# Storing the residual and gate table in the stage between two attentions, on SyncE's queue

## The chip, the cores and the metric

The kernel runs on one core of a Trainium2 chip. The metric is the device time of one execution in microseconds (us). A core has TensorE (PE, matmuls and transposes), VectorE (DVE), ScalarE (ACT), GpSimd (POOL) and SyncE (SP), each with its own instruction stream, and 16 transfer (DMA) engines that all streams share. SyncE here does nothing but issue transfers and wait.

## The reference, cut to what matters

A small diffusion-style transformer of two blocks on x of shape 16 x 512 x 256 (batches B = 16, tokens T = 512, channels C = 256). Each block has a modulation from a condition vector and a gate per batch and channel. The second block is what matters here:

```
x = x + ga * causal_attention(modulated layernorm(x))     # first attention
h = layernorm(x) * (1 + cb) + sb                          # the source of the experts' layer
a = full_attention(h)                                     # second attention
x1 = layernorm(h + a @ Wo + bo)                           # and each token picks one of 4 experts
x = x + gb * layernorm(x1 + expert(x1))                   # needs x and gb again, token by token
```

The last line works on tokens sorted by expert. So x and the gate gb have to lie in DRAM as a table, one row per token, from which rows are gathered: 256 floats of x and 256 floats of gb. The gate depends on the batch alone, so that in the table the same 256 floats are written 512 times for each batch. This table is `residual_dram` (8192 rows of 2 KB).

## The kernel before

`build` runs stages one after the other, with a barrier between each two: setup, retention, channel mix, rotary and projections, first attention (`attention_phase` with causal true), the stage between the attentions (`output_and_qkv_phase`, called the middle stage below), second attention (`attention_phase`, full), routing, and experts. The activations x stay in SBUF from the first to the last (`k.x`, 16 batches of 4 x 256 floats in each of 128 partitions), and the middle stage is the last that changes them.

**Attention** (`attention_phase`). 16 batches, each in 4 groups of 4 heads. For each group TensorE makes scores by queries (L1154) from which VectorE takes row maxima (L1301), two groups ahead; the maxima are transposed (L1166), split in two bf16 rows `mrow` (L1258, L1305) and put by two small transfers on SyncE's queue (L1101) into two extra rows of the query stack `qs`. One group later the scores by keys (L1175) use them, so that the maximum is subtracted by the matmul; ScalarE takes the exponential (L1243) and TensorE multiplies by the values (L1186). SyncE issues, per group, first the two maxima rows, then the 12 loads of stacks for the batch after next (L1087), once per batch the store of the outputs (L1116) and a load of values (L1096). Its stream is in program order: each group begins with a wait for `mrow_done`. GpSimd spreads the values into `vp` (L1360, four pieces in the middle of a batch) and, in the second attention, calls `store_residual` at the end of its own program for a batch: one transfer of x (512 KB from SBUF, L1349) and one of the gate from `mrows_dram` with the row repeated 512 times (512 KB from DRAM to DRAM, L1351). At the end of the stage it waits for all of them.

**Middle stage** (`output_and_qkv_phase`). 16 batches. TensorE transposes the attention outputs `att` (L201), projects them (L1510); VectorE multiplies by the gate and adds to x (L1624, L1627) and takes the layer norm; the result is transposed again, scaled to `hT` and projected to values (L1525) and to queries and keys (L1534). ScalarE, VectorE and GpSimd split the latter into three bf16 parts (L1591, L1648, L1681). Projections of one batch run beside the output projection of the batch three ahead. SyncE's loop issues for each batch, in this order: the store of the source (L1458, 512 KB), the loads of gate (L1446, 128 KB) and attention outputs (L1447, 512 KB) for the batch four ahead once VectorE has multiplied by the previous gate, two modulation rows (L1453, 128 KB each), the store of values (L1462, 512 KB), and after the last split the store of parts (L1465, 1536 KB). `att` has one buffer, the values, parts, source and modulation have two. The last four batches' stores of values and parts come one after the other behind the loop.

Of the kernel before, what the change touches and what calls it, by code (L numbers as in the profile page):

```python
# [5 lines left out]
F32 = mybir.dt.float32  # L6
# [4 lines left out]
P = 128  # L11
C = 256
CB = C // P
T = 512
J = T // P
# [964 lines left out]
def attention_phase(nc, k, tag, causal):  # L980

    with ExitStack() as ctx:
        sb = lambda n, s, t=F32: ctx.enter_context(nc.sbuf_tensor(f"{tag}_{n}", s, t))
        sem = lambda n: nc.alloc_semaphore(f"{tag}_{n}")
        ps = lambda n, s: ctx.enter_context(nc.psum_tensor(f"{tag}_{n}", s, F32))
        B = k.B
        half_B = B // 2
        GR = NH // G4
        U = GR * J
# [33 lines left out]
        select_done, row_mask_set = sem("select_done"), sem("row_mask_set")  # L1023
        evac_done, oT_done, rec_done, att_done = sem("evac_done"), sem("oT_done"), sem("rec_done"), sem("att_done")
        att_stored = sem("att_stored")
        residual_stored = sem("residual_stored")
        block = ctx.enter_context(nc.Block())
        weights_ready = select_done if causal else exp_done

# [27 lines left out]
        def moved(b, i, p, g, by):  # L1057

            over, group = divmod(g + by, GR)
            return b + over, i + (p + over) // 2, (p + over) % 2, group  # L1060
# [282 lines left out]

        @block.gpsimd
        def _(pool):
            def store_residual(b):

                rows = k.residual_dram[bass.ds(b * T, T)]
                nc.gpsimd.dma_start(rows[:, 0:C].rearrange("(j p) c -> p j c", p=P), k.x[:, bass.ds(b * J, J), :]  # L1349
                                    ).then_inc(residual_stored, 16)  # L1350
                nc.gpsimd.dma_start(rows[:, C:2 * C], k.mrows_dram[3, b].partition_broadcast(T)  # L1351
                                    ).then_inc(residual_stored, 16)

            def expand_v(b, i, p, j):
                if j == 0:
                    pool.wait_ge(v_loaded[p], 16 * (i + 1))
                    if not (isinstance(b, int) and b < 2):
                        pool.wait_ge(pv_done, U * (b - 1))
                heads = vd[p][:, j, :].rearrange("p (h e) -> p h e", e=HD)
                nc.gpsimd.tensor_tensor(vp[p][:, j, :, 0:HD], heads, one[:].unsqueeze(2).to_broadcast([P, NH, HD]),  # L1360
                                        ALU.mult).then_inc(v_exp, 1)

            def drop_later_keys(b, u, pr):

                kt = u % J
                pool.wait_ge(exp_done, 2 * U * b + 2 * u + pr + 1)
                block = pT[:, u % 2, 2 * pr:2 * pr + 2, kt * P:(kt + 1) * P]
                nc.gpsimd.affine_select(block, block, pattern=[[0, 2], [1, P]], compare_op=ALU.is_ge, fill=0.0, base=0,  # L1368
                                        channel_multiplier=-1).then_inc(select_done, 1)

            def step(b, i, p, last=False):
                for u in range(U):
                    if causal:
                        for pr in range(2):
                            drop_later_keys(b, u, pr)
                    if U // 2 <= u < U // 2 + J and not last:
                        b1, i1, p1, _ = moved(b, i, p, 0, GR)
                        expand_v(b1, i1, p1, u - U // 2)
                    if u == U - 1 and not causal:
                        store_residual(b)  # L1380

            for p in range(2):
                nc.gpsimd.memset(vp[p][:, :, :, HD:VW], 1.0)
            nc.gpsimd.memset(one[:], 1.0).then_inc(ones_done, 1)
            pool.wait_ge(ones_done, 1)

            for p in range(2):
                nc.gpsimd.memset(ks[p][KS:KX, :, :], 1.0).then_inc(k_ones, 1)
                pool.wait_ge(k_ones, p + 1)
            for j in range(J):  # L1390
                expand_v(0, 0, 0, j)
            for b in range(B):
                step(b, b // 2, b % 2, last=(b == B - 1))
            if not causal:
                pool.wait_ge(residual_stored, 32 * B)


def output_and_qkv_phase(nc, k, d):


    with ExitStack() as ctx:
        sb = lambda n, s, t=F32: ctx.enter_context(nc.sbuf_tensor("mid_" + n, s, t))
        sem = lambda n: nc.alloc_semaphore("mid_" + n)
        ps = lambda n, s: ctx.enter_context(nc.psum_tensor("mid_" + n, s, F32))
        B = k.B
# [21 lines left out]
        v_done, vb_done = sem("v_done"), sem("vb_done")  # L1427
        smod_loaded = [sem(f"smod_loaded{i}") for i in range(2)]
        src_scaled, src_done = sem("src_scaled"), sem("src_done")
        src_stored = [sem(f"src_stored{i}") for i in range(2)]  # L1430
        v_stored = [sem(f"v_stored{i}") for i in range(2)]
        parts_stored = [sem(f"parts_stored{i}") for i in range(2)]
# [4 lines left out]
        @block.sync  # L1437
        def _(sp):
            for ap, name in ((wo, "w_out"), (wq, "Wq"), (wk, "Wk"), (wv, "Wv")):
                sp.dma_start(ap[:], d[name].rearrange("(k p) n -> p k n", p=P)).then_inc(weights, 16)  # L1440
            sp.dma_start(bv[:], d["rows"][ROWS.index("bv")].partition_broadcast(P)).then_inc(weights, 16)

            def load(b):
                if not (isinstance(b, int) and b == 0):
                    sp.wait_ge(yg_done, b)
                sp.dma_start(gate[:], k.mrows_dram[2, b].partition_broadcast(P)).then_inc(gate_loaded, 16)  # L1446
                sp.dma_start(att[:], k.att_dram[b]).then_inc(att_loaded, 16)  # L1447

            def load_modulation(b, p):
                if not (isinstance(b, int) and b < 2):  # L1450
                    sp.wait_ge(src_done, b - 1)
                for n, row in enumerate((4, 5)):
                    sp.dma_start(smod[p][:, n, :], k.mrows_dram[row, b].partition_broadcast(P)  # L1453
                                 ).then_inc(smod_loaded[p], 16)

            def store_source(b, p):
                sp.wait_ge(src_done, b + 1)
                sp.dma_start(k.src_dram[b], src[p][:]).then_inc(src_stored[p], 16)  # L1458

            def store(b, p):  # L1460
                sp.wait_ge(vb_done, b + 1)
                sp.dma_start(k.v_dram[b], v[p][:]).then_inc(v_stored[p], 16)  # L1462
                sp.wait_ge(mid_done, NB * b + NB)
                sp.wait_ge(lo_done, NB * b + NB)
                sp.dma_start(k.parts_dram[b].rearrange("s n p t -> p s n t"), parts[p][:]).then_inc(parts_stored[p], 16)  # L1465

            load(0)
            load_modulation(0, 0)
            load_modulation(1, 1)
            load(1)  # L1470
            load(2)
            load_modulation(2, 0)
            store_source(0, 0)
            load(3)
            with sp.Fori(0, rounds - 2) as i:
                for p in range(2):
                    store_source(2 * i + p + 1, 1 - p)
                    load(2 * i + p + 4)
                    load_modulation(2 * i + p + 3, 1 - p)
                    store(2 * i + p, p)  # L1480
            store_source(B - 3, 1)
            load_modulation(B - 1, 1)
            store_source(B - 2, 0)
            store_source(B - 1, 1)
            store(B - 4, 0)
            store(B - 3, 1)
            store(B - 2, 0)
            store(B - 1, 1)
            for p in range(2):
                sp.wait_ge(v_stored[p], 16 * rounds)  # L1490
                sp.wait_ge(src_stored[p], 16 * rounds)
                sp.wait_ge(parts_stored[p], 16 * rounds)

        @block.tensor
        def _(pe):
# [856 lines left out]
def cleared(nc):  # L2352

    return nc.cleanup_on_exit()


def build(nc, d, out, B, upto="all"):
    k = Core()
    k.B = B
    with ExitStack() as ctx:  # L2360
# [29 lines left out]
        if upto not in "AB":  # L2390
            with cleared(nc):
                rotary_qkv_phase(nc, k, d)
            with cleared(nc):
                attention_phase(nc, k, "causal", True)
            with cleared(nc):
                output_and_qkv_phase(nc, k, d)
        if upto == "all":
            k.residual_dram = nc.dram_tensor("residual_dram", (B * T, 2 * C), F32, kind="Internal").ap()
            with cleared(nc):
                attention_phase(nc, k, "full", False)  # L2400
            k.CAP = B * T + PAIR
            k.ROWS_ALL = NE * k.CAP + PAIR
            k.NT = B * T // PAIR + NE - 1
            k.rows_dram = nc.dram_tensor("rows_dram", (k.ROWS_ALL, ROW), F32, kind="Internal").ap()
            k.next_row = sb("next_row", [P, NE])
            k.moe_w2 = sb("moe_w2", [P, NE, FB, C])
            k.moe_loaded = ctx.enter_context(nc.semaphore("moe_loaded"))
            with cleared(nc):
                route_phase(nc, k, d)
            with cleared(nc):  # L2410
                expert_phase(nc, k, d, out.rearrange("n p c -> (n p) c"))
            return
# [64 lines left out]
```

## Time and profile before

| | us |
|---|---|
| median of 3 runs | 3626.1 |
| the runs | 3614.4, 3626.1, 3626.9 |
| the profiled execution | 3614.9 |
| its span | 3613.1 |

| stage, in the profiled execution | from us | to us |
|---|---|---|
| first attention | 1101 | 1715 |
| middle stage | 1715 | 2041 |
| second attention | 2041 | 2893 |
| routing and experts | 2893 | 3613 |

Times in the rows are microseconds from the start of the span. A row of the timeline has its start, its duration, engine, line, operation, what it writes and reads, a count (merged rows), and in brackets the idle time before it and what ended that. SPq and POOLq are the issuing of transfers on the queues of SyncE and GpSimd. A row of the windows has the stretch and its length, the busy time of PE, PEld (weight loads), DVE, ACT and POOL, then the granted clock of TensorE as a share of full speed, the mean busy share of the 16 transfer engines and what they moved in GB/s.

### The profile page before, as it was taken

The numbers are of one execution on the slowest core, as the hardware profiler recorded it, in microseconds if no ns is written. First come the engines' busy times: TensorE is split into PE (matmuls) and PEld (weight loads), VectorE is DVE, ScalarE is ACT, GpSimd is POOL, SyncE is SP. The second block draws the span as 40 slices with busy tenths as digits, with TensorE's granted clock in tenths as the row PEclk, the third lists the DMA queues.
The fourth block names the chain that finished last, engine by engine and source line by source line (L and its number), as shares of the span: only waits on it lengthen the run. The fifth ranks groups of instructions, "written<-read, shape, count | busy, mean of one in ns | idle before, by whom it ended". The sixth has DMA issues, their size and how long they took to land. (4 is left out here: it accounts for less than half of the span.)

```text
span 3613.1 us, 59818 instructions
## 1 busy us (share of the span) xinstructions
PE 3256.2 (90%) x17316; PEld 1907.2 (53%) x17317; DVE 2330.0 (64%) x5701; ACT 1628.0 (45%) x2465; POOL 1418.9 (39%) x1752
## 2 busy tenths in 40 slices
PE   4999999698996999998799699999999975799998
PEld 3566666575662444444566223333333254688887
DVE  2465564576885888986466488898888667222322
ACT  0323322453553666666244266666666622233332
POOL 0345445344774444443366400000000057355555
PEclk7999999899996999999899799999999988899999
DMA  2000000001447343331366654434443154444442
GB/s 91 15 22 22 15 22 3 16 12 43 153 149 146 120 119 119 119 119 52 122 213 204 152 126 109 102 98 105 108 104 95 36 204 137 164 142 143 148 141 75
DMA packets 273643, 369.21 MB, mean 102 GB/s; under 512 B 45186, under 2 KB 230642, under 8 KB 273522
## 3 DMA queue, kind: packets, MB, share of 16 engines
q1 hardware_dynamic: 253042, 314.17, 27.4%
q0 software_dynamic: 16640, 50.48, 6.4%
q10 hardware_dynamic: 3840, 3.15, 0.7%
q8 instruction: 51, 0.84, 0.1%
q14 instruction: 70, 0.57, 0.1%
HBM read 249.17 MB, written 128.18 MB: 104 GB/s over the span
## 5 line engine op out<-in xcount | busy, mean ns | idle before, releaser
L1301 DVE TENSOR_REDUCE full_mx<-full_psS 128x1 f32<-128x512 f32 x1024 | 660.6, 686 | 128.5 <-PE full_psS L1154 126.8
L1243 ACT ACTIVATE full_pT<-full_psT 128x1024 f32<-128x1024 f32 x512 | 497.1, 1021 | 256.9 <-PE full_psT L1175 251.7
L1243 ACT ACTIVATE causal_pT<-causal_psT 128x1024 f32<-128x1024 f32 (+3 forms) x512 | 338.7, 709 | 216.1 <-PE causal_psT L1175 215.6
L1154 PE MATMUL full_psS<-full_ks,full_qs 96*128 96x512 bf16 x1024 | 363.2, 397 | 20.8 <-DMA full_ks<-parts_dram 18.9
L1368 POOL TENSOR_SCALAR_AFFINE_SELECT causal_pT<-causal_pT 128x256 f32<-128x256 f32 x512 | 205.9, 408 | 348.6 <-ACT causal_pT L1243 343.1
L1175 PE MATMUL full_psT<-full_qs,full_ks 98*128 98x512 bf16 x1024 | 313.2, 388 | 32.8 <-DMA full_qs<-full_mrow 32.4
L1301 DVE TENSOR_REDUCE causal_mx<-causal_psS 128x1 f32<-128x384 f32 (+1 forms) x512 | 301.0, 618 | 6.4 <-PE causal_psS L1158 4.0
L1360 POOL TENSOR_TENSOR full_vp<-full_vd,full_one 128x256 f32<-128x256 f32 x64 | 37.2, 610 | 679.3 <-PE full_psO L1186 657.4
L1154 PE MATMUL causal_psS<-causal_ks,causal_qs 96*128 96x128 bf16 (+3 forms) x1024 | 274.0, 310 | 22.9 <-DMA causal_ks<-parts_dram 19.6
L1154 PEld LDWEIGHTS full_psS<-full_ks,full_qs 96*128 96x128 bf16 x1024 | 99.9, 98 | 343.9 <-DVE full_mx L1301 227.9
L1186 PE MATMUL full_psO<-full_pT,full_vp 128*32 128x512 f32 x2048 | 278.8, 617 | 0.9 <-ACT full_pT L1243 0.6
L2239 PE MATMUL exp_psY<-moe_w,exp_hidT 128*128 x1120 | 253.1, 379 | 0.0
L2229 PE MATMUL exp_psH<-exp_x1T,exp_w 128*128 128x256 f32 x1120 | 250.2, 382 | 2.6 <-DMA exp_w<-in_moe_W 2.6
L1175 PE MATMUL causal_psT<-causal_qs,causal_ks 98*128 98x512 bf16 (+3 forms) x1024 | 226.4, 303 | 10.7 <-DMA causal_qs<-causal_mrow 9.2
L2277 ACT ACTIVATE exp_hidT<-exp_psH,exp_b 128x256 f32<-128x256 f32 x280 | 132.8, 474 | 228.5 <-PE exp_psH L2229 228.5
L2169 DVE TENSOR_TENSOR exp_t<-exp_psY,exp_rt 128x512 f32<-128x512 f32 x35 | 24.2, 691 | 324.1 <-PE exp_psY L2239 324.1
L2229 PEld LDWEIGHTS exp_psH<-exp_x1T,exp_w 128*128 128x128 f32 x1120 | 214.6, 192 | 32.7 <-DMA exp_w<-in_moe_W 3.0
L434 PE MATMUL ret_psY<-ret_w,ret_gT 128*128 128x256 f32 x1024 | 226.4, 379 | 0.8 <-ACT ret_gT L495 0.8
L424 PE MATMUL ret_psF<-ret_h1T,ret_w 128*128 128x512 f32 x512 | 226.8, 596 | 0.0
L1297 DVE CUSTOM_DVE_ANT_0 causal_psS<-causal_psS,causal_row_mask 128x128 f32<-128x128 f32 (+1 forms) x512 | 178.8, 370 | 72.0 <-PE causal_psS L1154 71.8
L2239 PEld LDWEIGHTS exp_psY<-moe_w,exp_hidT 128*128 128x128 f32 x1120 | 210.1, 190 | 27.2
L434 PEld LDWEIGHTS ret_psY<-ret_w,ret_gT 128*128 128x128 f32 x1024 | 192.1, 190 | 26.6 <-ACT ret_gT L495 1.6
(269 smaller groups left out, 5915.6 us busy)
## 6 DMA issues: line engine op xcount, KB each, us to landing
exp_w<-in_moe_W SPq DMA_DIRECT2D x35, 1024.0 KB, 6.4
parts_dram<-rot_parts SPq DMA_DIRECT2D x16, 1536.0 KB, 6.0
causal_qs<-parts_dram SPq DMA_DIRECT2D x384, 64.0 KB, 2.2
parts_dram<-mid_parts SPq DMA_DIRECT2D x16, 1536.0 KB, 6.0
full_qs<-parts_dram SPq DMA_DIRECT2D x384, 64.0 KB, 2.2
causal_ks<-parts_dram SPq DMA_DIRECT2D x360, 64.0 KB, 2.2
full_ks<-parts_dram SPq DMA_DIRECT2D x360, 64.0 KB, 2.2
exp_rt<-rows_dram SPq DMA_DIRECT2D x35, 260.0 KB, 3.0
```

The costliest lines, as they stand in the source:

```text
L424: last = nc.tensor.matmul(psF[:, f % 2, :], w1[:, cb, f * P:(f + 1) * P], h1T[:, cb, :], start=(cb == 0), stop=(cb == CB - 1))
L434: last = nc.tensor.matmul(psY[:, j, :], gT[:, f, j * P:(j + 1) * P], w2[:, f, :], start=(f == 0), stop=(f == FB - 1))
L1154: last = nc.tensor.matmul(psS[:, m, 0:seen(qt)], qs[p1][0:KS, h, qt * P:(qt + 1) * P], ks[p1][0:KS, h, 0:seen(qt)], start=True, stop=not b ...
L1175: last = nc.tensor.matmul(psT[:, pr, n, first_q(u):T], ks[p][0:KX, h, u * P:(u + 1) * P], qs[p][0:KX, h, first_q(u):T], start=True, stop=True)
L1186: last = nc.tensor.matmul(psO[VW * n:VW * (n + 1), first_q(u):T], vp[p][:, u, G4 * g + n, :], pT[:, u % 2, n, first_q(u):T], start=(u == 0 ...
L1243: nc.scalar.activation(pT[:, u % 2, 2 * pr:2 * pr + 2, first_q(u):T], psT[:, pr, :, first_q(u):T], ACT.Exp, scale=HD ** -0.5).then_inc(exp ...
L1297: nc.vector.tensor_tensor_reduce(out=scores, in0=scores, in1=row_mask[qt][:], scale=1.0, scalar=LOWEST, op0=ALU.add, op1=ALU.max, accum_ou ...
L1301: nc.vector.reduce_max(out, scores, axis=AX.X).then_inc(max_done, 1)
L1368: nc.gpsimd.affine_select(block, block, pattern=[[0, 2], [1, P]], compare_op=ALU.is_ge, fill=0.0, base=0, channel_multiplier=-1).then_inc( ...
L2229: last = nc.tensor.matmul(hidden_block(f), w1[p][:, cb, f * P:(f + 1) * P], x1T[:, cb, :], start=(cb == 0), stop=(cb == CB - 1))
L2239: last = nc.tensor.matmul(psY[:, s, :], hidT[:, f, s * P:(s + 1) * P], w2[:, bass.ds(e, 1), f, :].rearrange("p o f -> p (o f)"), start=(f ...
L2277: nc.scalar.activation(hidT[:, f, :], hidden_block(f), ACT.Relu, bias=b1[:, bass.ds(e, 1), f]).then_inc(hid_done, 1)
```

## The change

The residual and gate table is stored in the middle stage. `store_residual` moves from GpSimd's program in `attention_phase` to SyncE's in `output_and_qkv_phase`, with the same two transfers per batch, and is called right after the store of parts of the same batch; the four calls for the last batches come between the stores of those batches. SyncE waits for all of them at the end of the stage. In the second attention GpSimd neither stores nor waits.

```diff
@@ attention_phase
-        residual_stored = sem("residual_stored")
...
-            def store_residual(b):
-
-                rows = k.residual_dram[bass.ds(b * T, T)]
-                nc.gpsimd.dma_start(rows[:, 0:C].rearrange("(j p) c -> p j c", p=P), k.x[:, bass.ds(b * J, J), :]
-                                    ).then_inc(residual_stored, 16)
-                nc.gpsimd.dma_start(rows[:, C:2 * C], k.mrows_dram[3, b].partition_broadcast(T)
-                                    ).then_inc(residual_stored, 16)
...
-                    if u == U - 1 and not causal:
-                        store_residual(b)
...
-            if not causal:
-                pool.wait_ge(residual_stored, 32 * B)
@@ output_and_qkv_phase
+        residual_stored = sem("residual_stored")
...
+            def store_residual(b):
+                rows = k.residual_dram[bass.ds(b * T, T)]
+                sp.dma_start(rows[:, 0:C].rearrange("(j p) c -> p j c", p=P), k.x[:, bass.ds(b * J, J), :]
+                             ).then_inc(residual_stored, 16)
+                sp.dma_start(rows[:, C:2 * C], k.mrows_dram[3, b].partition_broadcast(T)).then_inc(residual_stored, 16)
...
                     store(2 * i + p, p)
+                    store_residual(2 * i + p)
...
             store_source(B - 1, 1)
-            store(B - 4, 0)
-            store(B - 3, 1)
-            store(B - 2, 0)
-            store(B - 1, 1)
+            for b in range(B - 4, B):
+                store(b, b % 2)
+                store_residual(b)
...
+            sp.wait_ge(residual_stored, 32 * B)
@@ build
+            k.residual_dram = nc.dram_tensor("residual_dram", (B * T, 2 * C), F32, kind="Internal").ap()
             with cleared(nc):
                 output_and_qkv_phase(nc, k, d)
         if upto == "all":
-            k.residual_dram = nc.dram_tensor("residual_dram", (B * T, 2 * C), F32, kind="Internal").ap()
```

## Rows read from the trace of the kernel before

**Rows 1.** The page, busy time of each engine.
```profile
PE 3256.2 (90%) x17316; PEld 1907.2 (53%) x17317; DVE 2330.0 (64%) x5701; ACT 1628.0 (45%) x2465; POOL 1418.9 (39%) x1752
```

**Rows 2.** Waits, second attention, 2060 to 2890: total us, times, longest.
```profile
PE full_psT L1175 <- DMA full_qs<-full_mrow: 32.4, 15, 4.1
```

**Rows 3.** Waits, first attention, 1180 to 1700.
```profile
PE causal_psT L1175 <- DMA causal_qs<-causal_mrow: 0.2, 1, 0.2
```

**Rows 4.** Timeline of SyncE, second attention: the issues of the maxima rows.
```profile
2064.44 1.41 SPq L1101 DMA_DIRECT2D full_qs<-full_mrow  x2
...
2117.66 1.14 SPq L1101 DMA_DIRECT2D full_qs<-full_mrow  x2
...
2217.43 1.15 SPq L1101 DMA_DIRECT2D full_qs<-full_mrow  x2
...
2229.41 1.61 SPq L1101 DMA_DIRECT2D full_qs<-full_mrow  x2
...
2243.79 1.15 SPq L1101 DMA_DIRECT2D full_qs<-full_mrow  x2
...
2873.14 1.14 SPq L1101 DMA_DIRECT2D full_qs<-full_mrow  x2
```

**Rows 5.** Timeline of SyncE, first attention, across the end of a batch.
```profile
1537.66 1.14 SPq L1101 DMA_DIRECT2D causal_qs<-causal_mrow  x2
...
1546.55 1.15 SPq L1101 DMA_DIRECT2D causal_qs<-causal_mrow  x2
```

**Rows 6.** Timeline of all engines, second attention, 2226 to 2241.
```profile
2228.65 0.80 POOL L1349 DMA_DIRECT2D residual_dram<-x_res  x1
...
2229.45 0.66 POOL L1351 DMA_DIRECT2D residual_dram<-mrows  x1
...
2231.26 5.20 SPq L1087 DMA_DIRECT2D full_qs<-parts_dram  x6
...
2237.91 0.60 PE L1175 MATMUL full_psT<-full_qs,full_ks 98*128 98x512 bf16 x2 [2.16 <-DMA full_qs<-full_mrow]
```

**Rows 7.** Windows, second attention.
```profile
2190.00:2226.00 36.00, 36.00 (x211) 11.93 (x207) 33.23 (x58) 25.44 (x31) 0.00 (x0) 1.00 0.39 115
2232.00:2238.00 6.00, 3.84 (x26) 1.52 (x23) 4.02 (x8) 1.98 (x3) 0.00 (x0) 1.00 0.94 74
2810.00:2816.00 6.00, 5.99 (x33) 1.74 (x31) 5.20 (x9) 4.52 (x6) 0.00 (x0) 0.96 0.82 67
```

**Rows 8.** Window after the wait for the maxima row that ended at 2288.31.
```profile
2288.00:2293.00 5.00, 4.69 (x15) 1.09 (x15) 1.98 (x3) 2.05 (x2) 0.00 (x0) 0.52 0.77 158
```

**Rows 9.** Windows, middle stage.
```profile
1864.00:1881.00 17.00, 16.11 (x65) 10.57 (x64) 11.01 (x22) 7.42 (x11) 10.18 (x9) 1.00 0.63 208
1984.00:1986.00 2.00, 2.00 (x7) 0.80 (x6) 1.97 (x2) 0.69 (x1) 1.78 (x1) 1.00 0.70 78
2018.00:2024.00 6.00, 6.00 (x23) 4.17 (x22) 2.30 (x3) 1.95 (x3) 2.31 (x2) 0.95 0.07 27
2024.00:2030.00 6.00, 5.96 (x14) 2.12 (x13) 2.18 (x4) 3.10 (x5) 1.98 (x2) 1.00 0.99 350
2030.00:2035.00 5.00, 0.47 (x2) 0.00 (x0) 1.21 (x2) 1.83 (x3) 2.64 (x3) 1.00 0.00 0
```

**Rows 10.** Timeline of SyncE, middle stage, one batch.
```profile
1864.76 0.35 SPq L1447 DMA_DIRECT2D mid_att<-att_dram  x1
...
1873.32 0.41 SPq L1465 DMA_DIRECT2D parts_dram<-mid_parts  x1
...
1881.90 0.35 SPq L1447 DMA_DIRECT2D mid_att<-att_dram  x1
```

**Rows 11.** Timeline of TensorE, middle stage: the transposes of attention outputs.
```profile
1873.17 1.06 PE L201 MATMUL mid_psA<-ident_sb,mid_att 128*128 128x128 f32 x8 [0.28 <-ACT mid_hT L1581]
...
1890.30 1.06 PE L201 MATMUL mid_psA<-ident_sb,mid_att 128*128 128x128 f32 x8
```

**Rows 12.** Transfers issued, 2807 to 2815: count, KB each, us from issue to landing.
```profile
residual_dram<-mrows POOLq DMA_DIRECT2D x1, 512.0 KB, 9.7
```

## What I predict, and why

> **What bounds the kernel now.** The page comes first. TensorE is busy for 90% of the span [rows 1]. The kernel is a chain of stages with a barrier between each two, so an average over the span says little: the change takes work out of one stage (the second attention, 2041 to 2890 us) and puts it into another (the middle stage, 1715 to 2041 us), and each has to be read by itself.
>
> In the second attention I read the waits: TensorE waits 15 times, 32.4 us in all, for the transfer of the maxima row, and that is no step of its arithmetic [rows 2]. The first attention runs the same code without the residual store. From 1180 to 1700 us it has one such wait, of 0.2 us [rows 3]. Next, the pace. SyncE issues the row of maxima once for each group of four heads, 64 times. Inside a batch the issues lie 11.98 us apart (2217.43 to 2229.41), but the one across the end of the batch comes after 14.38 us (2229.41 to 2243.79) [rows 4]. In the first attention the interval across the end of a batch is 8.89 us [rows 5], as long as its others.
>
> The timeline at such a place shows why. GpSimd issues the two residual stores at 2228.65 and 2229.45, SyncE issues the maxima row at 2229.41 [rows 4] and its next six loads take 5.20 us to issue, and TensorE stands until 2237.91 (2.16 us idle) [rows 6]. The transfer engines tell the rest: from 2190 to 2226 they are 0.39 busy at 115 GB/s, from 2232 to 2238 they are 0.94 busy and move only 74 GB/s [rows 7]. So the store of the gate, which reads one 1 KB row of DRAM 512 times and writes it 512 times, is slow and fills the engines, and the small urgent row stands behind it. At some places the stall costs more than itself: after the one at 2288 the granted clock fell from 1.00 to 0.52, TensorE's lower level, and TensorE had stood for 2.23 us before [rows 8].
>
> In the middle stage TensorE is the bound: 16.11 of 17 us busy, with the transfer engines 0.63 busy [rows 9]. Its end is another matter: after the last matmuls SyncE still stores parts, and the barrier waits for that.
>
> **Removed: 16 pairs of stores from the second attention.** From the first issue of the row at 2064.44 to the last at 2873.14 lie 63 intervals, 808.70 us [rows 4]. At 11.98 us each they would be 754.74 us, so 54.0 us are lost. From 2117.66 on it is 755.48 us for 59 intervals against 706.82, or 48.7 us. The 5.3 us between the two lie in the start of the stage, where the loads of the second batch crowd too; some of them will stay. I take **-52 us**, with 46 and 54 as bounds. All of it is on the path: between the stalls TensorE is busy for 36.00 of 36 us [rows 7], so it has nothing to catch up with. GpSimd's own issue time (0.8 and 0.66 us) lies beside other work and is worth nothing, and its wait for the stores is over long before the stage ends. What is late next is the ordinary pace of TensorE and VectorE, 11.98 us.
>
> **Added: the same 16 pairs in the middle stage, on SyncE's queue.** SyncE's issues are some 0.4 us each, and no wait is added in front of them; what they cost is the transfer engines' time and their place in the queue. The store of x (512 KB from SBUF) goes like the stores of parts, at 350 GB/s [rows 9], so 1.5 us. The copy of the gate is the unknown, since no such copy runs on SyncE's queue in this trace. Its bounds: two loads of the same sort of row, 128 times each, moved 78 GB/s at a busy share of 0.70 when nothing else ran, hence 111 GB/s and 4.7 us for 512 KB [rows 9]; and the copy itself on GpSimd's queue, nearly alone from 2810 to 2816, moved 67 GB/s [rows 7], hence 7.8 us. I take 6 us, the middle, as neither row has both its queue and its target.
>
> The Trainium skill ("DMA: Bandwidth & Descriptors", the anatomy of one DMA on the GpSimd path) has a transfer cost about 2.0 us fixed plus its bytes at 436 GB/s, which is an estimate of 1.2 us of engine time for the copy in place of 6. The trace disagrees for this copy: 67 GB/s where it ran nearly alone.
>
> *Steady part.* A batch takes 17.1 us (from the load at 1864.76 to the next at 1881.90) [rows 10], the mean of the batches is 17.3. The transfer engines are now busy for 0.63 x 17 = 10.7 us of it. With x and the gate that becomes 10.7 + 1.5 + 6 = 18.2 us, 0.9 us more than TensorE needs. The queue is worked off in order: after parts (issued at 1873.32) come x, the gate, the source store, and only then the next load of attention outputs, issued at 1881.90. That load now has from 1864.76 to 1873.17 in the batch shown, 8.4 us, before TensorE transposes what it brought [rows 10, 11]. In the next batch parts take 4.5 us of engine time (1.5 MB at 350 GB/s) from about 1875, x to 1881, the gate to 1887, the source to 1888.5, the load to 1890: just when it is wanted at 1890.30 [rows 11]. So the cover is used up by the same amount that the sum gives. Eleven of the pairs stand ahead of such a load: **+10 us**; with a copy of 4.7 us nothing, with 7.8 us 11 x 2.7 = 30 us.
>
> The same page (queues, rings and completion order) says that each transfer engine takes turns between its queue rows, packet by packet. By that rule a load on another row would pass the copy, and this change gives that up. The trace shows little of that protection: the row of maxima stood on another queue than the copy, and TensorE waited.
>
> *End of the stage.* The last four batches' stores follow each other, and now each brings its pair: 4 x 7.5 = 30 us of engine time behind or between them. The engines are idle there for 5.6 us (share 0.07 from 2018 to 2024) and 5.0 us (share 0.00 from 2030 to 2035) [rows 9], and the pairs of the batches before fill these. The barrier waits for the rest, as the change lets SyncE wait for all of the stores: 30 - 10.6 = **+19 us**; 14 us with 4.7, 27 us with 7.8.
>
> **Sum.** -52 + 10 + 19 = -23 us. The profiled execution took 3614.9 us (span 3613.1, and 1.8 us around it), which gives 3592. The runs shown reach from 3614.4 to 3626.9 with the median at 3626.1, so against the median the forecast is **3603 us**. With a copy of 4.7 us it is -52 + 14 = -38, with 7.8 us it is -52 + 30 + 27 = +5.
>
> **Rivals.**
> *The copy is quick on SyncE's queue.* If the slowness lies in how GpSimd's queue is fed and not in the row read 512 times, the copy costs 1.5 us like x. The steady part is then 13.7 of 17.3 us, free, and the end 4 x 3 - 10.6 = 1 us: -51 us, 3575. For it: GpSimd's queue was never compared with another here. Against it: the 111 GB/s of the lone row loads on SyncE's queue [rows 9].
> *The copy is slower, and the middle stage becomes bound by transfers.* This is the case on the other side. At break-even the copy takes 7.5 us; from there every further microsecond costs 15 (eleven batches and four at the end). At 9.7 us, what the last copy of the second attention took from issue to landing [rows 12], the steady part costs 11 x 4.6 = 51 and the end 34: -52 + 85 = +33 us, 3659. For it: in order in one queue nothing can pass it, and 1 KB pieces may go one by one between DRAM and DRAM. Against it: landing holds fixed time that the engines don't spend.
> *The stalls stay.* If the loads of the last group themselves make the stall, nothing is gained and the sum is +29 us, 3655. The first attention speaks against it [rows 3, 5].
>
> **How the numbers follow.** A measurement of this kernel can tell about 0.5%, 18 us, from no change. My sum stays beyond -18 us up to a copy of 6.3 us and passes +18 us at 8.7 us. A copy between 4.7 and 7.8 us has a chance of 0.50 (0.30 of it up to 6.3 us); shorter than 4.7 us 0.25, about half of it the full-rate rival; between 7.8 and 8.7 us 0.04; beyond 0.17; stalls that stay 0.04. So faster 0.30 + 0.25 = 0.55, within 0.24, slower 0.21. The range goes from the quick copy (3575, less 5 us for the lower level of the runs) to 3648, about a copy of 9 us.
>
> **What would show it.** In the second attention the wait for the row of maxima is gone after the first batches, the issues lie 11.98 us apart throughout, and first to last take some 757 us in place of 808.7. In the middle stage the issues of attention loads lie 17.3 to 18.5 us apart, the transfer engines' busy share is over 0.9, and a wait of the transposes for that load appears. The stage's last landing comes some 19 us later after the last matmul than now. The time from the copy's issue to its landing on SyncE's queue is the number on which the sign hangs. Wrong would be the forecast above all if the copy is well off 6 us, or if the loads and stores that now stand behind it have less cover than I found.

## The result, and the profile after

The changed kernel takes 3586.1 us (median of 4 runs, 3583.8 to 3591.1) against 3621.0 us for the kernel before in the same set of runs. The ratio is 0.991 with a 95% interval of 0.9889 to 0.993: faster by 0.9%, or 34.9 us between the medians. The profiled executions went from 3614.9 to 3584.8 us, spans 3613.1 to 3582.9, which is -30.2 us. The page of the changed kernel has TensorE at the same share of the span, and 16.8 MB less on the software queue (GpSimd's), 33.70 MB against 50.48.

```profile
PE 3235.2 (90%) x17316; PEld 1907.1 (53%) x17317; DVE 2323.9 (65%) x5701; ACT 1628.4 (45%) x2465; POOL 1395.5 (39%) x1720
...
q0 software_dynamic: 12032, 33.70, 3.0%
```

Where the time went is read from the borders of the stages on SyncE's queue. First the timeline of SyncE in the kernel before: the first load of the middle stage, its last load of attention outputs, the last store of parts, the first load of the second attention and the first of the routing.

```profile
1714.91 0.41 SPq L1440 DMA_DIRECT2D mid_wo<-in_w_out  x1
...
1968.09 0.35 SPq L1447 DMA_DIRECT2D mid_att<-att_dram  x1
...
2034.45 0.38 SPq L1465 DMA_DIRECT2D parts_dram<-mid_parts  x1
2041.47 2.69 SPq L1087 DMA_DIRECT2D full_qs<-parts_dram  x6
...
2893.19 0.40 SPq L1781 DMA_DIRECT2D rou_wo<-in_Wo  x1
```

The same in the changed kernel (its line numbers have shifted), with the end of the middle stage, the first load of the second attention (2064.30) and the issues of the maxima rows that answer to [rows 4]:

```profile
1715.25 0.40 SPq L1428 DMA_DIRECT2D mid_wo<-in_w_out  x1
...
1972.06 0.35 SPq L1435 DMA_DIRECT2D mid_att<-att_dram  x1
...
2014.60 1.20 SPq L1459 DMA_DIRECT2D parts_dram<-mid_parts  x1
2015.84 10.38 SPq L1450 DMA_DIRECT2D residual_dram<-x_res  x1
2026.27 1.33 SPq L1452 DMA_DIRECT2D residual_dram<-mrows  x1
2027.64 2.37 SPq L1456 DMA_DIRECT2D v_dram<-mid_v  x1
2030.11 0.38 SPq L1459 DMA_DIRECT2D parts_dram<-mid_parts  x1
2030.53 7.60 SPq L1450 DMA_DIRECT2D residual_dram<-x_res  x1
...
2044.06 0.37 SPq L1459 DMA_DIRECT2D parts_dram<-mid_parts  x1
2044.47 6.74 SPq L1450 DMA_DIRECT2D residual_dram<-x_res  x1
2051.25 1.62 SPq L1452 DMA_DIRECT2D residual_dram<-mrows  x1
2064.30 2.91 SPq L1086 DMA_DIRECT2D full_qs<-parts_dram  x6
...
2087.28 1.19 SPq L1100 DMA_DIRECT2D full_qs<-full_mrow  x2
...
2242.42 1.14 SPq L1100 DMA_DIRECT2D full_qs<-full_mrow  x2
...
2254.49 1.15 SPq L1100 DMA_DIRECT2D full_qs<-full_mrow  x2
...
2842.39 1.14 SPq L1100 DMA_DIRECT2D full_qs<-full_mrow  x2
...
2862.44 0.41 SPq L1776 DMA_DIRECT2D rou_wo<-in_Wo  x1
```

| stretch | before | after | difference |
|---|---|---|---|
| start to the middle stage | 1714.9 | 1715.3 | +0.3 |
| middle stage, to its last load of attention outputs | 253.2 | 256.8 | +3.6 |
| from there to the second attention | 73.4 | 92.2 | +18.9 |
| second attention, to the routing | 851.7 | 798.1 | -53.6 |
| routing and experts, to the end of the span | 719.9 | 720.5 | +0.6 |

In the second attention the interval across the end of a batch, 14.38 us in [rows 4], is now 2254.49 - 2242.42 = 12.07, and first to last issue is 755.1 us instead of 808.7. No wait of TensorE for the maxima row is left between 2060 and 2890, and the longest time that such a row takes to land in that stretch fell from 8.6 to 2.0 us. This is the last row of the view of the tile `full_mrow`, changed kernel:

```profile
DMA to landing us min/median/max: 1.6/1.7/2.0
```

The waits for the row alone were 32.4 us [rows 2], less than the 53.6 us won. The windows from the first to the last of these issues, before and changed, show the other part:

```profile
2064.00:2874.00 810.00, 776.48 (x4312) 251.86 (x4311) 692.06 (x1188) 532.02 (x627) 57.60 (x92) 0.97 0.42 100
...
2087.00:2843.00 756.00, 754.45 (x4308) 248.88 (x4311) 691.06 (x1188) 530.96 (x627) 34.85 (x60) 1.00 0.28 84
```

TensorE's idle time fell from 33.5 to 1.6 us, and its busy time for the same matmuls from 776.5 to 754.5 us, while the granted clock rose from 0.97 to 1.00. So about 32 us of the gain are stalls, and 22 us are matmuls that no longer run at the lower clock.

In the middle stage the predicted wait is there: TensorE's transposes wait 15 times for the load of attention outputs, 41.8 us in all, instead of 4 times and 26.1 us (waits of the changed kernel, 1710 to 2060):

```profile
PE mid_psA L201 <- DMA mid_att<-att_dram: 41.8, 15, 13.3
```

The windows of the changed kernel for the steady part, for a part of the end, and for the last copy when nothing else runs:

```profile
1780.00:1972.00 192.00, 176.38 (x706) 117.88 (x705) 119.98 (x232) 82.55 (x122) 115.71 (x89) 1.00 0.86 258
...
2016.00:2024.00 8.00, 6.02 (x9) 2.71 (x10) 2.25 (x3) 3.84 (x6) 2.30 (x2) 0.58 0.49 157
2058.00:2062.00 4.00, 0.00 (x0) 0.00 (x0) 0.00 (x0) 0.00 (x0) 0.00 (x0) 0.50 0.76 73
```

The copy alone moves 73 GB/s on SyncE's queue too (67 on GpSimd's, [rows 7]), so 512 KB take 7.2 us at this rate; queue and engine that issue it are not what makes it slow.

### The profile page after: what moved, and what is told of

The parts are those of the page before. It is cut to its first block and busy times, and to the rows that moved or that the text cites. A ratio compares the mean times of both kernels' runs of the same rounds, so it can differ in the third digit from the quotient of the medians.

```text
span 3582.9 us, 59877 instructions
## 1 busy us (share of the span) xinstructions
PE 3235.2 (90%) x17316; PEld 1907.1 (53%) x17317; DVE 2323.9 (65%) x5701; ACT 1628.4 (45%) x2465; POOL 1395.5 (39%) x1720
## 3 DMA queue, kind: packets, MB, share of 16 engines
q0 software_dynamic: 12032, 33.70, 3.0%
## 5 line engine op out<-in xcount | busy, mean ns | idle before, releaser
L1174 PE MATMUL full_psT<-full_qs,full_ks 98*128 98x512 bf16 x1024 | 305.7, 380 | 0.3
L1174 PE MATMUL causal_psT<-causal_qs,causal_ks 98*128 98x512 bf16 (+3 forms) x1024 | 226.1, 303 | 11.8 <-DMA causal_qs<-causal_mrow 10.3
L434 PEld LDWEIGHTS ret_psY<-ret_w,ret_gT 128*128 128x128 f32 x1024 | 192.2, 190 | 26.5 <-ACT ret_gT L495 1.6
```

What stands on the lines that cost most here:

```text
L434: last = nc.tensor.matmul(psY[:, j, :], gT[:, f, j * P:(j + 1) * P], w2[:, f, :], start=(f == 0), stop=(f == FB - 1))
L1174: last = nc.tensor.matmul(psT[:, pr, n, first_q(u):T], ks[p][0:KX, h, u * P:(u + 1) * P], qs[p][0:KX, h, first_q(u):T], start=True, stop=True)
```

## The experiments

The theory: one transfer, the copy that reads one 1 KB row of DRAM 512 times, fills the 16 transfer engines at a low rate; in the second attention it makes the stalls, in the middle stage the longer end. The rivals: the place, GpSimd's queue, any copy from DRAM to DRAM, or the number of stores. For each run two lengths are given: the middle stage (first issue in it to the first issue of the second attention; 326.6 us before, 349.0 changed) and the maxima rows (first to last transfer issued; 809.3 and 755.6 by the same count). Single executions can be compared by these lengths only so far: the maxima rows agree within 1.2 us where nothing stalls (755.4 to 756.6). The middle stages agree within 2 us where its program is that of the kernel before (325.9 to 327.8), and e8 below has 2.9 us in a part that is the same as in the changed kernel. Where no interval stands, a time is of one profiled execution.

**e1, the copy replaced in the second attention.** In the kernel before:

```diff
-                nc.gpsimd.dma_start(rows[:, C:2 * C], k.mrows_dram[3, b].partition_broadcast(T)
+                nc.gpsimd.dma_start(rows[:, C:2 * C].rearrange("(j p) c -> p j c", p=P), k.x[:, bass.ds(b * J, J), :]
```

> The kernel before, with the pair still on GpSimd's queue in the second attention, but the gate half of the table filled by a second store of x from SBUF in place of the DRAM to DRAM copy of the gate (so the gates that the experts read are wrong, the bytes written are the same). My theory: the copy makes the stalls, because it holds the transfer engines for about 6 us at 70 GB/s; an SBUF store of the same size takes 1.5 us. The issues of the maxima rows then lie 11.98 us apart, first to last about 757 us instead of 808.7, total near 3563 (-50). Rival, any extra store there makes them (place and GpSimd's queue, not the form): stalls of 1 to 7 us at each batch's end stay, total within 10 us of the kernel before.

Measured: 3561.6 us, middle stage 326.1, maxima rows 755.6. Place, queue, number and bytes are as before, and all of the stall is gone. At the end of a batch, the timeline (SyncE and GpSimd) shows both stores beside an issue of maxima rows and 12.07 us to the next; the window behind them has TensorE busy throughout, where [rows 7] had 3.84 of 6 us:

```profile
2219.42 0.80 POOL L1349 DMA_DIRECT2D residual_dram<-x_res  x1
2220.17 1.61 SPq L1101 DMA_DIRECT2D full_qs<-full_mrow  x2
2220.21 0.75 POOL L1351 DMA_DIRECT2D residual_dram<-x_res  x1
...
2232.24 1.15 SPq L1101 DMA_DIRECT2D full_qs<-full_mrow  x2
```

```profile
2226.00:2232.00 6.00, 6.00 (x38) 1.80 (x34) 5.57 (x10) 4.70 (x7) 0.00 (x0) 1.00 0.49 165
```

**e2, the copy replaced in the middle stage.** The same edit in SyncE's `store_residual` of the changed kernel.

> The changed kernel, with the gate half filled by a second store of x from SBUF in place of the copy (the gates are wrong, the bytes written the same). It prices the copy in the middle stage. My theory: the middle stage is 22.9 us longer than before (3.0 in the steady part, 18.9 behind the last load of attention outputs) mainly because of the copy; with SBUF stores the steady part costs 0 and the end 4 x 3 - 10.6, so 1 to 5 us: the stage about 18 us shorter than in the changed kernel, total near 3566. Rival, the bytes and the number of transfers cost, not the form: the stage stays within 5 us of the changed kernel's, total near 3583.

Measured: 3566.0 us, middle stage 329.9, maxima rows 755.6. Of the 22.5 us that the change added to the middle stage, the copy's form makes 19.1; two quick stores per batch cost 3.4. The transfer engines are 0.79 busy from 1780 to 1972.

**e3, a copy from 512 different rows.** In the changed kernel:

```diff
-                sp.dma_start(rows[:, C:2 * C], k.mrows_dram[3, b].partition_broadcast(T)).then_inc(residual_stored, 16)
+                sp.dma_start(rows[:, C:2 * C], d["x"][bass.ds(b * J, J)].rearrange("j p c -> (j p) c")).then_inc(residual_stored, 16)
```

> The changed kernel, with the copy reading 512 different rows of DRAM (the batch's rows of the input x) in place of the gate's one row 512 times; still DRAM to DRAM, the same size and queue (the gates are wrong). My theory, the one row read by all engines is what is slow: nearly alone, at the end of the stage, the copy moves well over 150 GB/s instead of 72, and the stage's end comes 10 to 15 us earlier than in the changed kernel. Rival, any copy from DRAM to DRAM in 1 KB pieces is slow: 60 to 90 GB/s again, and the stage as long as in the changed kernel.

Measured: 3567.2 us, middle stage 330.2, maxima rows 755.5. From DRAM to DRAM is not the reason: in this window, which holds most of the last copy and perhaps the last of the store of x ahead of it, 301 GB/s are moved. From the last store of parts to the second attention it takes 10.8 us, 0.6 more than with the second store of x in e2 (10.2). The end of the stage is 15.9 us shorter than in the changed kernel (76.3 against 92.2), where 10 to 15 were expected.

```profile
2041.00:2043.00 2.00, 0.00 (x0) 0.00 (x0) 0.00 (x0) 0.00 (x0) 0.00 (x0) 0.50 1.00 301
```

**e9 and e10, 16 rows, each read 32 times.** In the changed kernel, and with the same addresses on GpSimd's queue in the kernel before:

```diff
-                sp.dma_start(rows[:, C:2 * C], k.mrows_dram[3, b].partition_broadcast(T)).then_inc(residual_stored, 16)
+                sp.dma_start(rows[:, C:2 * C].rearrange("(e r) c -> e r c", e=16),
+                             k.mrows_dram[3].unsqueeze(1).to_broadcast([16, T // 16, C])).then_inc(residual_stored, 16)
```

> The changed kernel, with the copy reading 16 different rows of 1 KB (the gates of all 16 batches), each 32 times in a row, in place of one row 512 times; queue, size and target are the same, and the written gates are wrong. If it is the sharing of one row between the 16 transfer engines that is slow, each engine now keeps to a row of its own and the copy goes like that from 512 rows: middle stage 330 us, total 3563 to 3570. If reading one row again and again is slow by itself, it stays at 349 us and 3583. In between, 335 to 345 us, if the rows lie in one page of DRAM and share its limit.

> The kernel before, with the copy on GpSimd's queue in the second attention reading the same 16 rows 32 times each (the gates are wrong). Sharing theory: the stalls are gone, 755 to 757 us from first to last issue of maxima rows, total 3559 to 3566. Rereading theory: the stalls stay, total 3605 to 3620.

Measured: e9 3568.9 us, middle stage 330.4, maxima rows 755.5; e10 3559.3 us, middle stage 327.4, maxima rows 755.7. The last copy of the middle stage, behind the last parts and x in all three, takes from issue to landing as follows in the changed kernel, in e3 and in e9:

```profile
residual_dram<-mrows SPq DMA_DIRECT2D x1, 512.0 KB, 11.9
...
residual_dram<-in_x SPq DMA_DIRECT2D x1, 512.0 KB, 8.1
...
residual_dram<-mrows SPq DMA_DIRECT2D x1, 512.0 KB, 8.1
```

Reading the same row again and again is not slow, as each is still read 32 times; it is slow when all of the transfer reads one row. That each engine kept to one row follows from how the transfer would be split and isn't shown by the trace, so "one row, all engines" is the reading that fits, and "512 reads of one row" the fact. With e1 and e10 the copy's single source is settled as the cause of the stalls, in the place where the kernel before had it.

**e6, the queue without the place.** The pair stays in the second attention and goes on SyncE's queue. In `step` of SyncE's program:

```diff
+                if g == 2 and not causal and not (isinstance(b, int) and b < 0):
+                    store_residual(b)
```

> The kernel before, with the whole pair (x and the copy of the one gate row) kept in the second attention but issued on SyncE's queue, right behind the third group's loads of each batch and so ahead of the next issue of maxima rows in the same queue. It parts the queue from the place. My theory, the copy fills the engines wherever its instruction stands: the maxima row now waits in order behind it; the copy starts some 5 us before the row's issue and lasts 6 to 7, so the stalls stay but are smaller than in the kernel before: 10 to 40 of the 54 us lost are still lost, total 3573 to 3603. Rival, GpSimd's queue made the stalls: they are gone, total within 3 us of 3562. Rival, being in order makes it worse: the kernel before or slower, over 3615.

Measured: 3597.8 us, middle stage 325.9, maxima rows 786.5. TensorE still waits for the maxima rows (14 times, 22.8 us, between 2060 and 2890), and 31 us are lost against 755.6:

```profile
PE full_psT L1185 <- DMA full_qs<-full_mrow: 22.8, 14, 7.3
```

The stalls don't come from GpSimd's queue. With the row in order behind the copy they are smaller, 31 us in place of 54; but the pair now also starts some 4 us ahead of the row's issue and not beside it. Moment and queue were changed together here, so how much each gave isn't known. What is shown is that the row is late with the copy on another queue and with it on its own.

**e7, pairs three batches earlier.** In the changed kernel:

```diff
             def store_residual(b):
+                sp.wait_ge(x_done, b + 1)
...
             store_source(0, 0)
+            store_residual(0)
             load(3)
+            store_residual(1)
+            store_residual(2)
...
-                    store_residual(2 * i + p)
+                    store_residual(2 * i + p + 3)
...
+            store_residual(B - 1)
             for b in range(B - 4, B):
                 store(b, b % 2)
-                store_residual(b)
```

> The changed kernel, with each pair issued three batches earlier (as soon as x of the batch is final, behind a wait for x_done), so that only one pair is left among the last four batches' stores. Nothing is left out. My theory: the 18.9 us at the end of the middle stage are the pairs that stand between and behind the last stores; with one pair left, and that one ahead of the last parts, the end costs 0 to 6 us, the stage 329 to 337 us instead of 349, total 3566 to 3575. Rival, the pairs at the start of the stage delay its first loads as much: no gain, 3583 or more.

Measured: 3576.8 us, middle stage 340.8, maxima rows 755.6. The part up to the last load of attention outputs took 260.3 us (256.8 in the changed kernel) and the end 80.5 (92.2). So the pairs at the end are what costs there, 11.7 us less with three of them gone; but 3.5 us come back ahead of it, and the end keeps 7 us over the kernel before, one more than expected at most. So the stage came out 4 us over the range expected, and the whole 2 us. In the end the one pair left stood ahead of the stores of values and parts, for which ScalarE and VectorE then waited 13.9 and 13.7 us in one piece (6.3 and 5.5 us in the kernel before).

**e8, the last four pairs behind all stores.** In the changed kernel:

```diff
             for b in range(B - 4, B):
                 store(b, b % 2)
+            for b in range(B - 4, B):
                 store_residual(b)
```

> The changed kernel, with the last four pairs issued behind the stores of values and parts of all four batches. In the changed kernel SyncE's issues of x there took 10.4, 7.6 and 6.7 us with the transfer engines half idle, and the stores of values and parts came late behind them. If the sum of engine time rules the end: the idle time between the stores is not filled, 4 x 7.5 = 30 us stand behind the last parts, the stage ends 10 us later than in the changed kernel, total 3593. Rival, SyncE blocked behind the copy is what costs: parts leave on time, the four copies overlap with each other and with the x stores, the end is the same or up to 8 us earlier, total 3577 to 3586.

Measured: 3593.5 us, middle stage 355.6, maxima rows 755.4. From the last load of attention outputs to the last store of parts it took 66.7 us, as in the kernel before (66.4), where the changed kernel took 72.0; from there to the second attention 29.3 us against 20.2. Both held in part: SyncE being held up delays the parts by 5.6 us, and filling the idle time wins back more than that. The net is +3.7 us for the end, less than the 10 expected. Another 2.9 us of the 6.6 lie ahead of it, where the two programs do the same, and 1.7 us ahead of the stage, so that the total meets the 3593 of the first theory is chance. The four pairs, all behind the last parts, cost 22.3 us there (29.3 against 7.0 in the kernel before), 5.6 us each.

**Versions that beat both.** e4 writes the gate half of the table in the retention stage, on SyncE's queue, one copy per iteration behind the load of the gate (those of the first and the last batch behind the loop), and x in the middle stage; e5 the same with x in the second attention as before. e11 and e12 let the setup stage write each gate row 16 times to DRAM, and read these 16 rows as in e10 and e9. All four leave nothing out.

```diff
                 load_gate(b)
+                store_gate(b)
```

```diff
+            sp.dma_start(k.gates_dram, rowmod[:, 3, :].unsqueeze(1).to_broadcast([B, 16, C])).then_inc(stored, 16)
...
+                nc.gpsimd.dma_start(rows[:, C:2 * C].rearrange("(e r) c -> e r c", e=16),
+                                    k.gates_dram[b].unsqueeze(1).to_broadcast([16, T // 16, C])
```

> The changed kernel, with the gate half of the table written in the retention stage on SyncE's queue, one batch's copy per iteration, where the transfer engines are 0.2 busy or less; x is stored in the middle stage as in the change. If the copy is what costs in the middle stage: the second attention as in the changed kernel (755 us from first to last issue of maxima rows), the middle stage at 326 to 330 us instead of 349, the retention stage within 2 us of before (a batch takes 34 us there and the copy 7), total 3563 to 3568 against 3585, or 0.994 to 0.995 of the changed kernel and 0.985 of the kernel before. Rival, the stores of x and SyncE's issues make the end longer: 3578 or more. Rival, the copies in the retention stage delay its loads of x and gates: retention longer by 5 us per batch, some 70 us in all, total over 3630.

> The kernel before, with the gate half written in the retention stage as in the run before this one, and x stored by GpSimd in the second attention where it was. My theory: the place of the x stores is worth nothing by itself, only the copy did harm; in the second attention an SBUF store of 512 KB fits beside the loads (755 to 757 us from first to last issue of maxima rows, no waits for them), and the middle stage is back at 326.6 us where x stored in it made it 329.8. Total 3559 to 3564, some 3 us under the version with x in the middle stage, which makes it the fastest of all. Rival, stores by GpSimd still cost 1 us and more per batch in the second attention: 3575 or more.

> The kernel before, complete: the setup stage also writes each batch's gate row 16 times to DRAM (256 KB in one more store), and the copy in the second attention reads these 16 rows, 32 times each. Sharing theory: no stalls, 755 to 757 us from first to last issue of maxima rows, the middle stage 326 to 327 us, setup longer by up to 3 us: total 3560 to 3566, 0.984 to 0.986 of the kernel before, without moving a store. If 16 neighbouring rows written for one batch still share a limit (they are 16 KB in all, as in the run before, so they should not): 3600.

> The changed kernel with the same 16 rows of the gate. Sharing theory: the middle stage 330 us, the second attention 755 to 757, total 3564 to 3570, 3 to 4 us over the run beside it: with a copy that costs what its bytes cost, moving the pair is worth nothing, as its last four still lengthen the end of the middle stage. Rival, the change of place keeps a gain of its own: at or under the run beside it.

| | median us | ratio to before (95%) | middle stage | maxima rows |
|---|---|---|---|---|
| the change | 3586.1 | 0.991 (0.9889 to 0.993) | 349.0 | 755.6 |
| e4, gate in retention, x in the middle | 3565.6 | 0.9861 (0.9844 to 0.9878) | 329.8 | 755.5 |
| e5, gate in retention, x in attention | 3564.8 | 0.9852 (0.9823 to 0.988) | 327.8 | 755.9 |
| e11, 16 gate rows, pair in attention | 3568.3 | 0.9863 (0.9838 to 0.9888) | 327.2 | 756.6 |
| e12, 16 gate rows, pair in the middle | 3570.7 | 0.9878 (0.9851 to 0.9905) | 329.3 | 755.7 |

The four can't be told apart by their intervals. All are about 1.2 to 1.5% faster than the kernel before, and against the change their middle stages are 19 to 22 us shorter. The interval of e12 still overlaps with that of the change (0.9889 to 0.993), but each of its four runs (3570.5 to 3578.6) lies under each of the change's (3583.8 to 3591.1). Where x or the pair stands is worth about 2 us in the middle stage (327.2 and 327.8 against 329.3 and 329.8), which lie behind the last store of parts (7.0 us to the second attention against 10.8 and 8.6), and nothing that the whole time shows. e4 came out as expected. e5 was expected 3 us under e4 and is 0.8 us under it, and its total is 0.8 us over its range; e11 and e12 are 2.3 and 0.7 us over theirs. Their setup stage ends 2 us later, as SyncE waits for a second store there, which was allowed for.

## Why the prediction held, and where its sum was off

The forecast was 3603 us, -23 us against the profiled execution; measured were 3586.1 and -30.2. The sign, the range (3570 to 3648) and the likeliest case came out. That they did is in part luck: the number on which the sign was said to hang, the price of the copy, was off. With the 7.2 us of the lone copy its own sum gives -52 + 23 + 24 = -5 us, no change that a measurement could tell. By its own steps:

- *Removed, -52 us*: measured -53.6, about 22 of it from the clock, which the prediction had noticed at one stall [rows 8] and not priced apart. The pace of 11.98 us is all that remains, with 12.07 at a batch's end. The view that carried this was the comparison with the first attention, which runs the same code without the store [rows 3, 5]. e1 shows that it was the copy; the x store that went with it cost nothing.
- *Steady part, +10 us*: this is the term that was mis-sized. Measured were +3.0 us over the eleven intervals from the load at 1779.90 to the one at 1972.06 (192.2 us against 189.2). The engines' busy time per batch is 0.86 x 192 / 11 = 15.0 us against 0.60 x 188 / 11 = 10.3, so the pair takes 4.7 us and not 7.5, and the copy some 3.3 after 1.5 for x. Alone it is 7.2 us at a busy share of 0.76, hence 5.5 us of engine time, so among others it takes less. The step "parts, x, the gate, the source, the load, one after the other" counted with the 16 engines as one server. A reading that would fit is that each engine works off its own share of the queue and goes on with the next transfer when it is through; no row by engine shows it. With 15.0 of 17.3 us the sum of engine time would give nothing at all, and the sign of a busy share over 0.9 didn't come (0.86). The 3.0 us come from a load that arrives late behind the slow copy: the wait for it did appear, at 1.0 to 1.7 us per batch, and TensorE's slack of 0.9 us per batch (177.7 of 188 us busy before) took most of it. With the quick copy of e3 in the same place the eleven intervals are 189.2 us again.
- *End of the stage, +19 us*: measured +18.9, but not by the sum that gave it; the agreement is luck. The sum had 30 us of engine time less 10.6 us of idle time filled. In the trace the parts of the last batch leave 5.6 us late (72.0 us behind the last load instead of 66.4), and 20.2 us instead of 7.0 pass from there to the next stage. SyncE stood 10.4, 7.6 and 6.7 us in single issues of x with the engines 0.49 busy from 2016 to 2024, so the idle time wasn't filled as assumed, and the step "SyncE's issues are some 0.4 us each" failed here. That a pair takes less than 7.5 us offset it: 5.6 us in e8, where all four stand one behind the other. e8 and e7 moved the end by +3.7 and -11.7 us as the pairs were put later and earlier.
- *The copy's price*: 6 us was taken between 4.7 and 7.8. The two bounds weren't worked out alike: 78 GB/s was divided by its busy share of 0.70, and 67 GB/s not by its 0.82, which would have given 6.4 us. Measured are 7.2 us of time and 5.5 of engine time alone, and 3.3 of engine time beside others. One number for both places was the error.
- *The quick copy* (queue feeding as the cause, -51 us): the cause it named is refuted by 73 GB/s on SyncE's queue. Its -51 us is nearly what e2 and e3 reach once the copy is made quick by its source (3566.0 and 3567.2 against 3614.9 us, -49 and -48). The Trainium skill's fit ("DMA: Bandwidth & Descriptors", the anatomy of one DMA) gives 1.2 us of engine time as an estimate. The trace of e3 has 1.7 us for 512 different rows (at 301 GB/s), and for one row it is 7.2 us at 73 GB/s, six times the estimate.
- *The middle stage bound by transfers* (+33 us) didn't occur: the engines were 0.86 busy, TensorE 176.4 of 192 us.
- *The stalls stay*: excluded by the trace of the change and by e1.

Against the median the forecast looks 17 us too high, of which 7 are the sum's; the rest is that the median of the kernel before stood at 3626.1 when it was made and at 3621.0, 3615.6, 3614.3 and 3616.8 in the later sets of several runs (the one run beside e9 and e10 took 3626.2).

## What to carry to other kernels

When a small urgent transfer lands late, look at what the transfer engines do in that moment: high busy share with a low rate (0.94 and 74 GB/s here, [rows 7]) led here to a transfer with a bad access pattern. Mending that (a source of 16 rows in place of one, e11) was worth more than moving it, 48 us in place of 35, each against the kernel before in its own set of runs, without touching the order of anything in these stages. A long transfer in one queue costs differently alone and among others, so the steady part and the end of a stage want prices of their own. And what is appended to the last batches of a stage ahead of a barrier is dear: +18.9 us for four pairs, 4.7 us each, and +3.6 us for the twelve before, 0.3 us each.

## What the runs showed of the hardware

- A copy from DRAM to DRAM of 512 rows of 1 KB moves 73 GB/s alone when all reads go to one row, and about 300 GB/s nearly alone when they go to 512 rows (301 in e3); with 16 rows read 32 times each the stage is as short as with 512 (330.4 and 330.2 us) and the last copy lands as soon (8.1 us).
- An instruction that issues a transfer took up to 10.4 us on SyncE in the end of the changed kernel's middle stage (10.4, 7.6 and 6.7 us for stores of x), while the transfer engines were half idle (0.49 busy from 2016 to 2024). In the same place the longest took 4.8 us with the quick copy of e3 and 4.0 us in e4, where no copy stands there. So slow copies lengthen it, but long issues come without them too. What SyncE waits for in that time isn't in the trace.
- The granted clock of TensorE fell to its lower level behind such stalls in the kernel before [rows 8]; so a stall of 2.23 us made an interval 5.7 us longer (2279.73 to 2297.37 is 17.64 us against 11.98). Over the whole stage the lower clock cost about 22 us beside 32 us of standing.
